# Moving the second value projection ahead of the denominators in a fused linear-attention and quantised-FFN layer

## The diff under test

On TensorE `project_v(1)` now comes straight after `project_v(0)`, ahead of the denominators and of the Hadamard products of tiles 2 and 3. On ScalarE the drain of this projection, `values(1)`, now comes ahead of the drain of the denominators. No instruction is added or taken away.

```diff
@@ ScalarE
                 hadamard_odd(0)
                 values(0)
                 hadamard_odd(1)
+                values(1)
                 act.wait_ge(den_full, i + 1)
                 wait(act, inv_stored, 16 * i)
                 act.activation(den[:], ps_y[1][:, 0:DEN_COLS], ACT.Identity, bias=eps_scaled[:, 0:1]).then_inc(den_ready, 1)
                 hadamard_odd(2)
                 hadamard_odd(3)
-                values(1)
                 move_residual()
@@ TensorE
                 hadamard(0)
                 hadamard(1)
                 project_v(0)
+                project_v(1)
                 denominators()
                 hadamard(2)
                 hadamard(3)
-                project_v(1)
```

## What the kernel has to compute

```
# x: (8, 2048, 512); H = 16 heads of D = 32; chunks of 128 tokens
xn = layernorm(x)
q, k, v = xn @ Wq.T, xn @ Wk.T, xn @ Wv.T
phi_q, phi_k = elu(q) + 1, elu(k) + 1               # by head, by chunk
A   = tril(phi_q @ phi_k.T)                         # inside a chunk
num = A @ v + phi_q @ S_prev                        # S: sum of phi_k.T @ v so far
den = A.sum(-1) + phi_q @ Z_prev + 1e-6             # Z: sum of phi_k so far
attn = (num / den) @ Wp.T + bp
xh  = xn @ Hadamard(512)
xq  = round(xh / s).clip(-8, 7) * s                 # s = max|xh| / 7 for each token
ffn = xq @ ternary(W_ffn).T
out = x + attn + ffn
```

## Where the time went without the edit

| | before |
|---|---|
| median of three runs | 2076.74 us |
| the profiled execution | 2075.52 us |
| its span | 2073.8 us |
| TensorE (PE) busy | 1977.8 us (95%) |
| VectorE (DVE) busy | 1760.1 us (85%) |
| GpSimd (POOL) busy | 1449.3 us (70%) |
| ScalarE (ACT) busy | 1123.2 us (54%) |
| chain that ended last | PE 72%, DVE 17%, issue 6% |
| granted TensorE clock | 0.998 |

### One profiled run, no edit

One profiled execution on the slowest core, in us unless ns is written; L12 is line 12 of the kernel. 1 busy time (PEld: TensorE's weight loads), 2 busy tenths in 40 slices (PEclk: granted clock), 3 DMA queues, 4 the chain that ended last, 5 costly groups with the idle time before them and its releaser, 6 DMA issues.

```text
span 2073.8 us, 62097 instructions
## 1 busy us (share of the span) xinstructions
PE 1977.8 (95%) x24146; PEld 1059.6 (51%) x24146; DVE 1760.1 (85%) x2890; ACT 1123.2 (54%) x1879; POOL 1449.3 (70%) x1257
## 2 busy tenths in 40 slices
PE   4999999999999999999999999999999999999998
PEld 3554555555555555555545555455555555555454
DVE  7888888988888988889888889888888888898885
ACT  4565545655555655555655456555556555556552
POOL 5677676767766776766776767677667767667765
PEclk9999999999999999999999999999999999999999
DMA  4544434433424433334334244334344333343332
GB/s 148 91 98 96 95 67 96 104 94 87 103 59 112 99 97 89 82 82 109 95 96 97 67 97 104 94 87 101 61 112 99 97 89 80 83 109 94 95 77 54
DMA packets 399754, 191.63 MB, mean 92 GB/s; under 512 B 355952, under 2 KB 356080, under 8 KB 399728
## 3 DMA queue, kind: packets, MB, share of 16 engines
q1 hardware_dynamic: 399728, 191.27, 39.0%
HBM read 72.68 MB, written 34.60 MB: 52 GB/s over the span
## 4 chain that ended last, share of the span: by engine, by line
PE 72%; DVE 17%; issue 6%; ACT 1%; POOL 1%; DMA 0%; DVEq 0%; POOLq 0%; ACTq 0%; SPq 0%
PE ps_o L904 25%; PE ps_r L904 20%; PE ps_r L1017 7%; PE ps_y L1055 6%; DVE phi_q L741 6%; PE ps_o L923 6%; PE ps_y L1027 4%; DVE z_cum L750 3%; DVE z_cum L761 3%; DVE stats L649 3%; PE ps_t L1043 2%; PE ps_y L958 2%; DVE phi_k L741 1%; ACT phi_e L557 1%; PE ps_t L904 1%
## 5 line engine op out<-in xcount | busy, mean ns | idle before, releaser
L552 ACT ACTIVATE phi_e<-ps_r,g_neg 128x512 f32<-128x512 f32 x256 | 176.0, 687 | 308.0 <-PE ps_r L904 305.9
L807 DVE TENSOR_TENSOR a_sb<-ps_r,causal 128x512 f32<-128x512 f32 x512 | 317.4, 681 | 17.8 <-PE ps_r L1017 14.8
L453 POOL TENSOR_TENSOR ffn<-ffn,ws_row 128x512 f32<-128x512 f32 x128 | 186.2, 1455 | 176.7 <-ACT ffn L531 176.7
L750 DVE TENSOR_TENSOR_SCAN z_cum<-phi_k,z_carry 128x512 f32<-128x512 f32 x128 | 270.8, 2116 | 8.1 <-DVE phi_k L741 0.6
L437 POOL TENSOR_TENSOR k_tok<-kt_hi,kt_lo 128x512 f32<-128x512 f16 x128 | 148.0, 1157 | 158.2 <-DMA kt_lo<-k_lo 158.2
L531 ACT ACTIVATE ffn<-ps_o,u_max 128x512 f32<-128x512 f32 x128 | 88.1, 688 | 303.8 <-PE ps_o L923 299.4
L431 POOL TENSOR_TENSOR k_lo<-phi_k,k_hi 128x512 f16<-128x512 f32 x128 | 231.5, 1828 | 0.6 <-ACT k_hi L540 0.6
L389 POOL TENSOR_TENSOR u_round<-u_pair 128x256 f32<-128x256 f32 x256 | 177.1, 730 | 66.0 <-DVE u_pair L771 66.0
L398 POOL TENSOR_TENSOR o_sb<-both,xb 128x512 f32<-128x512 f32 x128 | 206.4, 1613 | 12.9 <-DVE both L663 12.9
L458 POOL TENSOR_TENSOR y_lo<-y_sb,y_hi 128x512 f16<-128x512 f32 x128 | 148.2, 1158 | 93.3 <-ACT y_hi L595 93.3
L554 ACT ACTIVATE phi_z<-ps_r,phi_scale,g_qk 128x512 f32<-128x512 f32 x256 | 197.5, 771 | 0.0
(11 more groups left out here) (188 smaller groups left out, 4585.4 us busy)
## 6 DMA issues: line engine op xcount, KB each, us to landing
x_in<-in_L_attn_x_dram SPq DMA_DIRECT2D x32, 1024.0 KB, 5.5
z_cum<-den_rows SPq DMA_DIRECT2D x128, 256.0 KB, 4.6
out_dram<-o_sb SPq DMA_DIRECT2D x32, 1024.0 KB, 4.6
xt_hi<-xh SPq DMA_TRANSPOSE x128, 2.4
xt_lo<-xl SPq DMA_TRANSPOSE x128, 2.4
kt_hi<-k_hi SPq DMA_TRANSPOSE x128, 3.1
kt_lo<-k_lo SPq DMA_TRANSPOSE x128, 2.5
qt<-q SPq DMA_TRANSPOSE x128, 2.4
```

Source lines behind the costliest of these rows:

```text
L453: pool.tensor_tensor(ffn[:, j % 2, :], ffn[:, j % 2, :], ws_row[:], ALU.mult).then_inc(ffn_ready, 1)
L552: act.activation(phi_e[:, m % 2, :], ps_p[m % 2], ACT.Relu, scale=g_neg[:, w:w + 1]).then_inc(parts, 1)
L750: dve.tensor_tensor_scan(z_cum[:, m, :], phi_k[:, m, :], phi_k[:, m, :], z_carry[:, m:m + 1], ALU.add, ALU.bypass).then_inc(z_ready, 1)
L807: dve.tensor_tensor(a_sb[:, m, :].rearrange("p (h n) -> p h n", h=HPB), ps_r[:, :, m * CHUNK:(m + 1) * CHUNK], causal[:, :].unsqueeze(1).b ...
```

## On the chip

New time over old: 1.0088, so slower.

The kernel after takes 2095.17 us (median of 4 runs, 2092.94 to 2096.76) against 2076.84 us before (2075.81 to 2077.61): the ratio is 1.0088, with a 95% interval of 1.007 to 1.0105. It became slower by 18.3 us, where 27 us less was forecast.

What follows compares the result with a forecast made beforehand. TensorE was taken to bound the kernel; the first chunk's values end 0.95 us earlier, VectorE takes 0.1, leaving about 0.85 us a group, 27 us over 32 groups: 2050 us predicted, range 2037 to 2064 us.

Steps and rivals of the forecast that it cites:

- Both gaps of TensorE vanish, 55.8 us: TensorE's waits ahead of the denominators (32.3 us) and of the first scores (23.5 us) both vanish, 1.75 us per group.
- The denominators and the reciprocal come 1.2 us later, the first masks 0.7 us later: On VectorE: it idles before the reciprocal, gets back 0.47 of the 1.2 us, and starts the first masks at 1025.1.
- Most of the gain survives, and VectorE's used-up slack takes only 0.1 us a group: From the first chunk's values to the group's end: most of their 0.95 us lead survives, VectorE taking 0.1 of it.
- 0.85 us a group, 27 us: Whole kernel: the net gain expected per group, and over 32 groups.
- The way to slower that was named, two DMA steps without slack behind the reciprocal: Reciprocals to first division: without DMA slack, 1.2 us delays it and every later mask, 2086 us; slower by over 0.2%: 0.04.

## Review

### Why the prediction was wrong

The main cause of the slowdown is a collision between VectorE and GpSimd, away from the lines that moved. TensorE's lead brings GpSimd's scaling of the first ffn result (L453) 0.3 us forward, between two instructions of VectorE (the low parts of the next input, L668), and the second of them takes 1.76 us instead of 0.68. Over the kernel those instructions grew from 84.9 to 118.1 us. With the scaling held back behind them and all else as changed, the kernel took 2067.31 us, against 2095.17 us with the collision and 2076.84 us before. With no wait added, and only ScalarE's drain of that result moved behind its next rounding so that the scaling came after both low parts, it took 2066.18 us.

Point by point:

- **Both gaps of TensorE vanish, 55.8 us.** Right. The waits of 32.3 us ahead of the denominators and of 23.5 us ahead of the first scores are gone from the trace after, and the first scores start 1.89 us sooner, counted from the group's first butterfly (L769).
- **The denominators and the reciprocal come 1.2 us later, the first masks 0.7 us later.** Right in kind, too small. 2.59 us of work in a gap of 1.04 us moves the denominators by 1.55 us, not by 1.2; in the group that was compared they came 1.51 us later, the reciprocal 1.32 and the masks 0.95 us. VectorE waits 39.6 us in total before the reciprocal, and the values of the first chunk wait 34.0 us for the masks.
- **Most of the gain survives, and VectorE's used-up slack takes only 0.1 us a group.** This step failed. It moved VectorE's instructions in time and left their durations as they were, and it didn't ask what GpSimd, which also moves, would run beside. In fact VectorE had caught up by the low parts (0.06 us ahead of its place before), then lost 1.08 us in one of them. Its second division started 1.02 us later than before, the masks behind it 0.86 us later, and the sum of the output projection and the ffn result, which the next ternary product waits for, 0.58 us later. TensorE waited 28.0 us for that sum over the kernel, where it had waited 0.9.
- **That a delay of VectorE at this place reaches the end** was shown on the kernel before the change: with that low part made to wait for GpSimd's scaling, and done 2.15 us later in the group that was read, it took 2134.34 us, 57 us more, or 1.83 us a group.
- **0.85 us a group, 27 us.** Even without the collision this was too much. With the scaling held back the gain was 2077.7 - 2067.3 = 10.4 us, 0.34 us a group (the kernel before took 2077.7 us when timed beside that run). There the scores of the second chunk start 0.53 us sooner than before (10.82 us after the first butterfly instead of 11.35), not 0.95. The main reason is that the masks came 0.93 us later instead of 0.7. They hold up both halves of the first chunk's values, by 0.54 and 0.55 us. A further 0.2 us goes at the first ternary product, which starts only 0.33 us sooner than before: the chain that ended last passes there through ScalarE's drain of the last value projection, which follows in order on VectorE's quantising and the next input's normalisation.

The values and the scores behind them, with the scaling held back (start us, us, instruction; in that kernel lines from 478 on stand two further down):

```profile
1026.42 0.64 PE L1057 MATMUL ps_y<-a_sb,v_tok 128*32 128x128 f32 x16 [0.54 <-DVE a_sb L809]
1027.62 0.64 PE L1057 MATMUL ps_y<-a_sb,v_tok 128*32 128x128 f32 x16 [0.55 <-DVE a_sb L809]
1028.19 0.95 PE L1019 MATMUL ps_r<-phi_q,phi_k 32*128 32x128 f32 x24
```

The same place before, where nothing was waited for:

```profile
1027.97 1.08 PE L1055 MATMUL ps_y<-a_sb,v_tok 128*32 128x128 f32 x32
1028.98 1.17 PE L1017 MATMUL ps_r<-phi_q,phi_k 32*128 32x128 f32 x32
```

The chain to the first ternary product with the scaling held back, in order of time (start us, us, what):

```profile
1028.77 1.20 DVE u_round L788
...
1030.00 0.03 ACT q L603
...
1030.53 0.80 ACT xh L512
1031.33 0.70 ACT xn L514
...
1032.46 0.58 ACT v_tok L582
...
1033.18 1.02 PE ps_o L925 x4
```

- **The way to slower that was named, two DMA steps without slack behind the reciprocal.** It isn't what happened: the first division waits for those transfers 1.4 us in the whole kernel after.

What the colliding instructions have in common can be read from the trace. L668 reads two operands in SBUF, `xn` and `xh`, and so does the scaling; the division L818, with one operand in PSUM, ran in its usual 0.68 us beside GpSimd's L437. The Trainium skill's page "SBUF — State Buffer", section "Who interferes with whom", states that VectorE and GpSimd share a pair of ports, that a `tensor_tensor` with both inputs in SBUF contends there with GpSimd's reads, and that whoever issues first has the pair for the whole instruction. The trace agrees: 1.08 us more for L668 when the scaling got in first, and 1.84 us instead of 1.28 for the scaling when it had to wait for both low parts. The runs show that these instructions hold each other up; that ports are the reason is the page's statement and is not shown by a run here.

### What to carry to other kernels

When work is moved to fill a gap on the busiest engine, ask which instructions of VectorE and GpSimd will newly run side by side, and look at those of VectorE that read two SBUF operands: here 0.3 us of shift decided whether the change was worth -10 us or +18 us. If an instruction that nobody touched has a longer mean after a change, look at its longest and at what runs on the other engine when it starts. Where the engine off the critical path has slack, let it wait: a wait on GpSimd turned the loss into a gain here, and cost nothing in the kernel before (2076.29 us with it, 2077.70 without).

### What the runs showed of the hardware

Two instructions of VectorE back to back kept GpSimd out for both, or let it in between, depending on tenths of a microsecond. In the kernel before, GpSimd's scaling, starting 0.58 us into the pair of low parts by the records, waited for both (1.84 us long). After, starting 0.32 us into it, it went in after the first, and VectorE's second took 1.76 us. The outcome was not mixed within a kernel: in all 31 groups before, the scaling started 0.58 to 0.65 us into the pair and the pair took 1.28 or 1.29 us; in all 31 after, it started at most 0.33 us into it and the pair took 2.36 or 2.37 us. A blocked instruction is recorded as busy, not as idle, so this loss shows in no list of waits of VectorE, only in the duration.
